# Self-attention: exponentials times V as fp32 matmuls instead of three 16-bit products

## The edit

V is kept once, as fp32 with its column of ones (`Vx`), and not as fp16 high and low parts. Weighing is one fp32 matmul per chunk of keys, with the fp32 exponentials stationary. All subtractions for low parts of exponentials and of V go, with their semaphores; PE waits for the exponentials themselves. `Vx` has its own place in SBUF and no longer a part of `heads`.

```diff
--- before.py
+++ after.py
@@ -154,7 +154,7 @@
 
-        xt, wm, wr, cst, headsK, headsQ, Vs, id16 = (keep[n] for n in ("xt", "wm", "wr", "cst", "headsK", "headsQ", "Vs", "id16"))
+        xt, wm, wr, cst, headsK, headsQ, Vx, id16 = (keep[n] for n in ("xt", "wm", "wr", "cst", "headsK", "headsQ", "Vx", "id16"))
         id32, wsum_o, pos_o = keep["id32"], keep["wsum_o"], keep["pos_o"]
@@ -212,7 +212,7 @@
         t_full, t_free = sem("t_full"), sem("t_free")
-        kv_full, kv_free = sem("kv_full"), sem("kv_free")
+        kv_full = sem("kv_full")
         q_full = sem("q_full")
@@ -347,7 +347,7 @@
                 if u == KP:
-                    pe.wait_ge(kv_free, 1)
+                    pe.wait_ge(cos_k, 1)
                 for k in (2 * kp, 2 * kp + 1):
@@ -377,7 +377,7 @@
                 act.wait_ge(kv_full, t + 1)
-                act.activation(Vs[:, t, :, 0:DH], psA[:, t, KV:2 * KV].rearrange("p (g d) -> p g d", g=G), ACT.Copy,
+                act.activation(Vx[:, t, :, 0:DH], psA[:, t, KV:2 * KV].rearrange("p (g d) -> p g d", g=G), ACT.Copy,
                                scale=sx[:, t:t + 1]).then_inc(v_hi, 1)
@@ -537,7 +537,7 @@
             dve.memset(ones[:], 1.0).then_inc(fixed, 1)
-            dve.memset(Vs[:, :, :, DH:DH + 1], 1.0)
+            dve.memset(Vx[:, :, :, DH:DH + 1], 1.0)
             dve.wait_ge(ident_in, 16)
@@ -609,8 +609,6 @@
                 turn(psA[:, t, 0:KV], KV, sx_k[:, t:t + 1], t, 0, t * KV).then_inc(cos_k, 1)
-                dve.scalar_tensor_tensor(Vs[:, t, :, DH + 1:], psA[:, t, KV:2 * KV].rearrange("p (g d) -> p g d", g=G),
-                                         sx[:, t:t + 1], Vs[:, t, :, 0:DH], ALU.mult, ALU.subtract).then_inc(kv_free, 1)
 
@@ -708,7 +706,6 @@
 EARLY_PAIRS = HP - 4
-LOW_ALONE = HP - 3
 CTX_OUT, CTX_LOW_AT, CTX_LOW_STEP = CTX_AT + CTX_STEPS + 1, 53, 2
@@ -721,18 +718,6 @@
 
-def dve_chunks(h):
-
-
-    return 2 if h % 2 == 1 and h < HP * KC // (2 * KC - 2) or h == HP - 4 else 1
-
-
-def low_of(h):
-
-    n = NT if h >= LOW_ALONE else dve_chunks(h)
-    return tuple(range(n)), tuple(range(n, NT))
-
-
 def attend_and_finish(nc, a, keep, parts, out):
@@ -749,7 +734,7 @@
 
-        xt, Wo, wr, cst, headsK, headsQ, Vs, id16 = (keep[n] for n in ("xt", "Wo", "wr", "cst", "headsK", "headsQ", "Vs", "id16"))
+        xt, Wo, wr, cst, headsK, headsQ, Vx, id16 = (keep[n] for n in ("xt", "Wo", "wr", "cst", "headsK", "headsQ", "Vx", "id16"))
         kB, vB, ctx_kv = keep["kB"], keep["vB"], keep["ctx_kv"]
@@ -773,7 +758,6 @@
         oT = lo[:, 1].rearrange("p c q -> p (c q)").rearrange("p (t k q) -> p t k q", t=QT, k=KC)
-        pt_hi = [pt[:, i].bitcast(BF16).rearrange("p c (q e) -> p c q e", e=2)[:, :, :, 1] for i in range(3)]
 
@@ -859,7 +843,6 @@
         max_row = [sem(f"max_row{i}") for i in range(2)]
-        lo_dve, lo_pool = sem("lo_dve"), sem("lo_pool")
         pv_done, o_free = sem("pv_done"), sem("o_free")
@@ -1041,15 +1024,12 @@
                 if t == 0:
-                    pe.wait_ge(lo_dve, h + 1)
-                    pe.wait_ge(lo_pool, min(h + 1, LOW_ALONE))
+                    pe.wait_ge(s_free, NT * (h + 1))
                     ring_wait(pe, o_free, h, 2)
                 for c in range(NT):
-                    pe.matmul(bank[:, t, :], pt_hi[h % 3][:, c, q], Vs[:, c, g, 0:DH + 1], start=(c == 0), stop=False)
-                    pe.matmul(bank[:, t, 0:DH], pt_hi[h % 3][:, c, q], Vs[:, c, g, DH + 1:], start=False, stop=False)
-                    mm = pe.matmul(bank[:, t, :], lo[:, h % 3, c, q], Vs[:, c, g, 0:DH + 1], start=False, stop=(c == NT - 1))
+                    mm = pe.matmul(bank[:, t, :], pt[:, h % 3, c, q], Vx[:, c, g, :], start=(c == 0), stop=(c == NT - 1))
                 if t == NT - 1:
@@ -1508,14 +1488,8 @@
             for step in range(STEPS):
-                h, c = divmod(step, NT)
                 if step == 2 * PER_G:
                     clear_context()
-                if c in low_of(h)[1]:
-                    pool.wait_ge(s_free, step + 1)
-                    ins = pool.tensor_tensor(lo[:, h % 3, c, :], pt[:, h % 3, c, :], pt_hi[h % 3][:, c, :], ALU.subtract)
-                    if c == low_of(h)[1][-1]:
-                        ins.then_inc(lo_pool, 1)
                 for i in pieces_at(step - 2):
@@ -1525,7 +1499,6 @@
                 if step == CTX_LOW_AT:
-                    pool.wait_ge(lo_pool, LOW_ALONE)
                     pool.wait_ge(ctx_split, 2)
@@ -1586,12 +1559,6 @@
                 dve.tensor_reduce(nm[:, g % 2, t, pr:pr + 1], bank_of(w)[0][:], AX.X, ALU.max, negate=True).then_inc(m_free, 1)
-
-            def low(h, c):
-                dve.wait_ge(s_free, NT * h + c + 1)
-                ins = dve.tensor_tensor(lo[:, h % 3, c, :], pt[:, h % 3, c, :], pt_hi[h % 3][:, c, :], ALU.subtract)
-                if c == low_of(h)[0][-1]:
-                    ins.then_inc(lo_dve, 1)
 
@@ -1723,10 +1690,6 @@
                     maxima(w)
-                if 1 <= h <= LOW_ALONE and c < dve_chunks(h - 1):
-                    low(h - 1, c)
-                if step > NT * LOW_ALONE:
-                    low(*divmod(step - 1, NT))
                 if h >= 3 and c == 2:
@@ -1743,7 +1706,6 @@
                         split_low(i)
-            low(HP - 1, NT - 1)
             for h in range(HP - 3, HP):
@@ -1826,9 +1788,9 @@
 
-        sizes = (NT * G * 3 * DH, QT * H * 3 * DH, NT * G * (2 * DH + 1))
+        sizes = (NT * G * 3 * DH, QT * H * 3 * DH)
         heads = sb("heads", [P, sum(sizes)], F16)
-        ends = [sum(sizes[:i + 1]) for i in range(3)]
+        ends = [sum(sizes[:i + 1]) for i in range(2)]
         keep = {
@@ -1846,7 +1808,7 @@
             "headsQ": heads[:, ends[0]:ends[1]].rearrange("p (t h c) -> p t h c", t=QT, h=H),
-            "Vs": heads[:, ends[1]:ends[2]].rearrange("p (t g c) -> p t g c", t=NT, g=G),
+            "Vx": sb("Vx", [P, NT, G, DH + 1], F32),
         }
```

## The computation

```python
x = x + attn(layernorm(x), ...)      # quantised projections, RoPE, 32 heads, 8 KV heads
x = x + xattn(layernorm(x), ctx, ctx, ..., mask)
x = x + ffn(layernorm(x), ...)

# inside attn, the part that the change acts on (DH = 32)
scores = jnp.einsum('bgrqd,bgkd->bgrqk', qg, k) * scale
attn = jax.nn.softmax(scores, axis=-1)
out = jnp.einsum('bgrqk,bgkd->bgrqd', attn, v)
```

## The kernel as it stood

| what | value |
|---|---|
| median of 3 runs (lowest, highest) | 281.08 us (280.19, 285.36) |
| profiled execution, time | 280.6 us |
| profiled execution, span of the slowest core (8 cores: 273.2 to 278.8) | 278.8 us |
| busy PE, weight loads (PEld), DVE, ACT, POOL | 213.7, 138.9, 212.5, 155.9, 138.4 us |
| matmuls of weighing: high x high, high x low, low x high | 256 each, 27.4, 26.5, 26.5 us busy |
| subtractions for low parts on POOL (L1516) | 34, 39.1 us busy, 1160 ns each |
| subtractions for low parts on DVE (L1592) | 30, 26.0 us busy, 884 ns each |
| fp32 matmuls of the context with 64 columns (L1065) | 32 records, 8.0 us busy |
| mean granted TensorE clock, core 3 | 0.920 |

### Its profile

One profiled execution on the slowest core, in us unless ns is written; L12 is line 12 of the kernel. 1 busy time (PEld: TensorE's weight loads), 2 busy tenths in 40 slices (PEclk: granted clock), 3 DMA queues, 4 the chain that ended last, 5 costly groups with the idle time before them and its releaser, 6 DMA issues.

```text
span 278.8 us, 5420 instructions; the slowest of 8 cores (273.2 to 278.8 us)
## 1 busy us (share of the span) xinstructions
PE 213.7 (77%) x2126; PEld 138.9 (50%) x2126; DVE 212.5 (76%) x401; ACT 155.9 (56%) x248; POOL 138.4 (50%) x164
## 2 busy tenths in 40 slices
PE   5501239987377768799999975589999999987984
PEld 2101226533133235476776643455789977554651
DVE  0749963599988999887699889978697554683673
ACT  0384563854425899964897695716635745332210
POOL 0002881866700445785487779920288966203030
PEclk9999999999869986775799997589999999999999
DMA  5999998100069722113123228655000000000004
GB/s 141 299 330 284 298 287 312 40 1 0 0 153 286 242 75 79 50 51 135 18 96 117 78 77 254 275 180 201 1 2 2 2 0 2 2 0 0 2 0 152
DMA packets 12380, 31.55 MB, mean 113 GB/s; under 512 B 5186, under 2 KB 5314, under 8 KB 11716
## 3 DMA queue, kind: packets, MB, share of 16 engines
q1 hardware_dynamic: 11008, 31.07, 35.1%
q10 hardware_dynamic: 1348, 0.14, 0.4%
HBM read 30.14 MB, written 1.05 MB: 112 GB/s over the span
## 4 chain that ended last, share of the span: by engine, by line
PE 37%; DVE 25%; ACT 7%; issue 3%; DVEq 0%; ACTq 0%
PE a_psO L1098 8%; DVE a_nm L1588 6%; DVE a_lo L1592 6%; PE a_psM L1098 4%; PE a_psM L1010 3%; PE a_psM L1124 2%; PE a_psS L1037 2%; ACT a_pt L1341 2%; DVE a_raw L1612 2%; PE a_psC L1098 2%; PE a_psC L1065 1%; DVE a_pt L1641 1%; DVE wq_late_lo L1621 1%; PE a_psO L1050 1%; PE a_psS L1109 1%
## 5 line engine op out<-in xcount | busy, mean ns | idle before, releaser
L1516 POOL TENSOR_TENSOR a_lo<-a_pt 128x512 f16<-128x512 f32 x34 | 39.1, 1160 | 35.0 <-ACT a_pt L1341 34.9
L1341 ACT ACTIVATE a_pt<-a_psS 128x512 f32<-128x512 f32 x64 | 36.8, 590 | 15.5 <-PE a_psS L1037 15.3
L1588 DVE TENSOR_REDUCE a_nm<-a_psM 128x1 f16<-128x512 f32 x60 | 39.8, 685 | 6.7 <-PE a_psM L1010 6.3
L1037 PE MATMUL a_psS<-a_st 97*128 97x512 f16 x64 | 28.7, 448 | 6.4 <-ACT a_pt L1341 6.1
L1050 PE MATMUL a_psO<-heads,a_pt 128*128 128x33 f16 x256 | 27.4, 187 | 6.2 <-DVE xt L1600 6.2
L1050 PEld LDWEIGHTS a_psO<-heads,a_pt 128*128 128x128 bf16 x256 | 23.2, 103 | 12.1 <-issue 9.3
L1010 PE MATMUL a_psM<-a_st 96*128 96x512 f16 x60 | 25.8, 442 | 2.0 <-DVE a_nm L1588 2.0
L1051 PE MATMUL a_psO<-heads,a_pt 128*128 128x32 f16 x256 | 26.5, 183 | 0.0
L1052 PE MATMUL a_psO<-heads,a_lo 128*128 128x33 f16 x256 | 26.5, 183 | 0.0
L1592 DVE TENSOR_TENSOR a_lo<-a_pt 128x512 f16<-128x512 f32 x30 | 26.0, 884 | 0.0
L1051 PEld LDWEIGHTS a_psO<-heads,a_pt 128*128 128x128 bf16 x256 | 22.5, 103 | 6.8 <-issue 3.6
(11 more groups left out here) (302 smaller groups left out, 690.4 us busy)
## 6 DMA issues: line engine op xcount, KB each, us to landing
p_raw_q<-wqT SPq DMA_DIRECT2D x8, 512.0 KB, 24.8
a_raw<-woT SPq DMA_DIRECT2D x8, 512.0 KB, 3.4
xt<-x SPq DMA_DIRECT2D x4, 512.0 KB, 8.6
Wo<-wo_nat SPq DMA_DIRECT2D x4, 512.0 KB, 26.2
a_raw<-wq SPq DMA_DIRECT2D x4, 512.0 KB, 7.3
a_pt<-wout SPq DMA_DIRECT2D x4, 512.0 KB, 5.4
a_raw<-wout SPq DMA_DIRECT2D x3, 512.0 KB, 9.6
p_nat_k<-wk_nat SPq DMA_DIRECT2D x1, 1024.0 KB, 13.1
```

The costliest lines, as they stand in the source:

```text
L1037: pe.matmul(psS[step % 2][:], st[0:97, g % ST_RING, 0, c * P:(c + 1) * P], st[0:97, g % ST_RING, 1 + pr, :], start=True, stop=True).then_i ...
L1341: act.activation(pt[:, h % 3, c, :], psS[step % 2][:], ACT.Exp).then_inc(s_free, 1)
L1516: ins = pool.tensor_tensor(lo[:, h % 3, c, :], pt[:, h % 3, c, :], pt_hi[h % 3][:, c, :], ALU.subtract)
L1588: dve.tensor_reduce(nm[:, g % 2, t, pr:pr + 1], bank_of(w)[0][:], AX.X, ALU.max, negate=True).then_inc(m_free, 1)
```

## Timing with the edit

The edit cost 32.4% of the run time.

The changed kernel takes 371.17 us (median of 4 runs, 370.18 to 372.81) against 281.49 us before (median of 4, 280.19 to 285.36): a ratio of 1.324, 95% interval 1.317 to 1.331, so about 90 us more. It is slower, as forecast, but beyond the slow end of the predicted range of 298 to 362 us.

The account below looks back on a forecast made before the run. PE was to bound self-attention: 105 us at full clock, 131 us at a mean clock of 0.80, 43 us more than before, giving 324 us; a few us returned in the tail made it 322 us, range 298 to 362 us.

Parts of the forecast that it names:

- PE becomes the bound, and DVE bounds nothing any more: Self-attention: without 64 subtractions on POOL and DVE, DVE falls from 79.2 to about 54 us; PE bounds all through.
- The price of one fp32 matmul, 0.25 us at full and 0.46 us at half clock: Weighing: 64-column price taken for 33 columns; four matmuls a step, 64 us over the stretch at full clock instead of 20.
- The clock stays at the mean of 0.80 that the stretch had before: Self-attention: at PE's earlier mean clock, 105 us of PE work become 131 us, 43 us more than before.
- the prediction's sum for PE: Self-attention at full clock: weighing 64, scores 14, row maxima about 12, transposes 6, context and sums 9 us: 105 us.
- mostly at half clock, 360 us and more: Self-attention: the case that the stretch runs mostly at half clock, giving 360 us and more for the kernel.
- The reverse outcome, an fp32 matmul at 0.15 us and 272 us in all: Weighing: 33-column matmuls cost only some 0.15 us, PE has 79 us to do; faster by over 2% had chance 0.03.

## Looking back

### Why the prediction was wrong

The main cause of the outcome is TensorE's clock. At full clock the fp32 matmuls would have cost little; but with them PE has half clock (0.50) while V is weighed, 171 us instead of 83, although it is busy all the time. The changed kernel took 371.2 us. The same kernel with four more 380-column fp16 matmuls in every step (fillers, whose result nobody reads) had full clock and took 327.0 us. Less the 41 us of those fillers (64 x 0.64 us) that is 286 us. Halving the 171 us of the changed kernel gives the same. So by this estimate some 85 of the 90 lost us are the half clock, and about 5 us the fp32 matmuls at full clock against the three 16-bit products and the subtractions that they replace, with the clock of the kernel before.

Point by point:

- **PE becomes the bound, and DVE bounds nothing any more: right.** After the change PE is busy for 170.6 of the 171.1 us between the first and the last matmul of weighing. DVE waits 82 us for PE. With the same subtractions gone and weighing cut to a single 16-bit product, the kernel took 279.0 us beside 282.2 us before: the loss is gone without the fp32 matmuls, and 65 us less of busy time on DVE and POOL brought no gain clear of the spread between runs.
- **The price of one fp32 matmul, 0.25 us at full and 0.46 us at half clock: too high.** It was read from a row with 64 columns, on the ground that the weight loads make up the cost. With 33 columns four matmuls take 0.81 us at full clock (0.20 us each) and 1.57 us at half (0.39 us each). The columns do count: 31 fewer save 0.05 us a matmul at full clock. Weighing takes 64 x 0.81 = 52 us at full clock, not 64 us, against 20 us for the 16-bit products. At half clock it is 64 x 1.57 = 100 us.
- **The clock stays at the mean of 0.80 that the stretch had before: this step failed, and it set the time.** The mean was carried over from another mix of work. In the changed kernel the granted clock is 0.50 (1.2 GHz) from 106 to 274 us, to the end of weighing, on every core. With the measured price of the matmuls and a clock of 0.80, the prediction's sum for PE (105 us, less the 12 us that weighing was priced too high) would have been 93 / 0.80 = 116 us for the stretch that took 88 us before, or about 310 us in all; the too high price hid part of the error in the clock. At a clock of 0.50 the same 93 us become 186 us, or about 379 us in all, near the 371.2 us measured. The branch "mostly at half clock, 360 us and more" named what happened, but it was put at the edge of the range and never summed: the prediction's own 105 us at half clock are 210 us, or about 403 us in all, far outside the range of 298 to 362 us.
- **The reverse outcome, an fp32 matmul at 0.15 us and 272 us in all: out.** It costs 0.20 us, and even at full clock the estimate is 286 us.

What the trace of before showed: from 126 to 136 us PE had half clock and was busy all the time (core 3; busy us of PE, granted clock, DMA share, GB/s):

```profile
126.00:136.00 10.00, 10.00 (x94) 0.50 0.22 72
```

The prediction said so itself and still took the mean clock over. Being busy was no guarantee of full clock, and the change makes PE's busy time sparser still. Twelve 16-bit matmuls sent 392 columns through in 0.31 us at full clock. The four fp32 ones send 132 columns of data and take 0.81 us for them.

Why the clock stays down was tried in five ways.

- That fp32 matmuls as such do it is ruled out twice: by the run with four fillers a step (full clock, all fp32 matmuls kept), and by a run with V stationary and the fp32 exponentials moving, one matmul of 512 columns a step in place of four of 33. That run, which doesn't compute the weighted sum and leaves out the division by the sums of the exponentials, had a clock of 1.00 from 100 to 190 us and took 289.7 us.
- One filler a step left the clock at half and made 387.4 us.
- Fillers in the first twelve steps alone held the clock up while they lasted. It fell to half 5 us after them, towards the end of 2 us of one-column matmuls, and the kernel took 360.2 us.
- A burst of sixteen fillers in each of four steps in the middle lifted it from half to full about 2 us into the first sixteen. Behind the burst it held for the 10 us in which scores and row maxima, and for the first 6 us also 256-column context matmuls, ran beside weighing. It fell about 5 us after the maxima ended, on all cores, with PE never idle (361.4 us).

So in this kernel the steps with four 33-column fp32 matmuls neither raised the clock nor, once little else stood beside them, kept it; enough wide matmuls beside them did both. What exactly makes the difference stays open. It isn't the share of time in weight loads alone: with four fillers a step they were busy for 99.8 of 125.5 us at a clock of 1.00, and with a single 16-bit product for only 26.4 of 40.0 us (120 to 160 us, slowest core) at 0.50. That last stretch, at half clock without any fp32 weighing, none of these runs explains. DMA traffic is not the cause: with four fillers a step the clock was 1.00 at a DMA share of 1.02 (204 to 210 us), and in the changed kernel it was 0.50 at a mean share of 0.16.

The Trainium skill's page "TensorE: Matmul & The Clock Gate", section "What's actually happening", says that the lower clock is the default state and that activity releases it. The burst that began at 196 us and lifted the clock agrees. The section "HAM oscillation — how this bites in real kernels" of that page of the Trainium skill gives the rule that PE should have no long idle gaps. Here PE was busy for 168 of 168 us and the clock stayed at 0.50, so the measurement decides: no idle time is not enough.

The same page of the Trainium skill says in "Weight-path perf modes — Fast Weight Load (FWL) and DoubleRow" that the fast weight load is on for 128 columns of weights that aren't FP32. The rows are in line with that: at full clock and with 128 columns of weights the median weight load lasts 98 ns in 16 bits and 192 ns in fp32, and records with 33 columns start 26 and 101 ns apart. How much of the second pair is the load and how much the moving columns isn't separated. The Trainium skill's page "FP8 and Floating Point Precision", section "TensorE Precision Notes", says that true FP32 goes through the array in four passes. Here 512 columns take 0.86 us in fp32 and 0.22 us in fp16, a factor of 3.9.

### What to carry to other kernels

Before changing what PE does, ask what the change does to its granted clock, and price the new work at both clocks: here the same fp32 matmuls cost about 5 us (an estimate) or about 90 us. A busy share of 100% says nothing of the clock; many small matmuls can leave PE at 1.2 GHz for a whole stage, so look for a form with few matmuls and long rows of moving columns (with one of 512 columns in place of four of 33 the clock stayed at 1.00 and the time was 289.7 us against 371.2 us, though that run didn't compute the right sum). And read a matmul's price from a row with the same number of columns, or from two rows with different numbers.

### What was not expected of the hardware

More work made the kernel faster: 256 extra matmuls with 380 columns each, which nobody reads, took it from 371.2 to 327.0 us. A quarter of them made it slower (387.4 us). And the clock went up within a single group of sixteen such matmuls, after 93 us at half clock with PE busy throughout. Granted clocks also differ from core to core of one die: in the run with a single 16-bit product one core had 0.50 and another 0.99 from 136 to 160 us.
